# A two-layer attention and expert kernel: key storage, projection order, list prefetch and gate steps rearranged

### What is the reference?

```python
# attention: 8 heads of two halves (hd 8), causal, B=4, S=1024
q = (x @ Wq.T) * scaling;  k = x @ Wk.T;  v = x @ Wv.T
attn = softmax(q k^T + causal)
w = attn[:, :, 0] - lam * attn[:, :, 1]
o = w @ v
o = o * rsqrt(mean(o * o, axis=-1) + EPS) * (1.0 - LAMBDA_INIT)
s = o @ Wo.T
# experts: top 2 of 8, 128 -> 256 -> 128
logits = x @ router_w.T;  probs = softmax(top2(logits))
y_e = gelu(x @ w1_e.T + b1_e) @ w2_e.T + b2_e
g = silu(sum over the two experts of probs * y_e)
x = x + s * g
```

### What does the change do?

The keys are stored once for each part (3 instead of 6 slots), and each load of keys is three DMAs that repeat the parts on chip. The last four projection groups are done between expert steps (after quads 1, 3, 5 and 7) in other banks, and the list ring has five buffers. The store of Y goes to ScalarE's queue. In the second attention, fetch, weighting, mix, tanh and gate are steps of the plan; the two weightings are done by ScalarE, and the row of x is fetched by the sync engine. `proj_bank(f, k)` gives banks 2, 3, 4 to the first four groups and 1, 7, 1 to the last.

```diff
-QPART = [0, 0, 0, 1, 2, 1]
-KPART = [1, 2, 0, 0, 0, 1]
-QRUNS = [(0, 0, 3, 1), (1, 3, 2, 2), (2, 4, 1, 1)]
-KRUNS = [(0, 2, 3, 1), (1, 0, 2, 5), (2, 1, 1, 1)]
+KPART = [0, 1, 2, 0, 1, 0]
+QRUNS = [(0, 0, 3), (1, 3, 2), (2, 5, 1)]
+KRUNS = [(0, 3), (3, 2), (5, 1)]
...
+XR = 5
...
+     "av": (4.63, -1.63), "out": (2.53, 1.58), "fetch": (0.5, 0), "mix": (1.3, 0), "tanh": (2.1, 0), "gate": (2.9, 0)}]
...
+        if layer == 1:
+            fetched = add("pool", Step("fetch", u), COST["fetch"], [(last("final", u - XGR), 0)])
+            row = add("sp", Step("fetch", u), COST["row"], [(last("final", u - XGR), told)])
+            done["x", u] = row
+            weighted = add("act", Step("weigh", u), COST["weigh"], [(fetched, COST["landed"])], aimed="mix")
+            mixed = add("pool", Step("mix", u), COST["mix"], [(weighted, told)])
+            key = add("act", Step("tanh", u), COST["tanh"], [(mixed, told), (last("gate", u - 2), told)])
+            done["gate", u] = add("pool", Step("gate", u), COST["gate"], [(key, told)])
...
-        key = add("pool", Step("final", u), COST["add"], [(key, told)], 1., "out")
+        if layer == 1:
+            tasks[key].after.append((done["gate", u], told))
+        key = done["final", u] = add("pool", Step("final", u), COST["add"][layer], [(key, told), (last("x", u), 2000)], 1., "out")
...
-                eng.dma_start(to[k % 2 * HALF:k % 2 * HALF + ROWS, b % 2, :, :].rearrange("r p t -> r (p t)"),
-                              src[b][:, k % 2].rearrange("s d p t -> s d (p t)")).then_inc(kv_in[b % 2], 16)
+                for s0, parts in KRUNS:
+                    row = k % 2 * HALF + s0 * DH
+                    eng.dma_start(to[row:row + parts * DH, b % 2, :, :].rearrange("r p t -> r (p t)"),
+                                  src[b][0:parts, k % 2].rearrange("s d p t -> s d (p t)")).then_inc(kv_in[b % 2], 16)
...
-                            for part, s0, ns, step in KRUNS:
-                                slots = slice(s0, s0 + step * (ns - 1) + 1, step)
-                                sp.dma_start(to[b][slots, :, :, :, at].rearrange("s h d p t -> (h d p) s t"),
-                                             PARTS[:, c, part, v + 1, None, lo:GROUP].broadcast_to([P, ns, GROUP - lo])).then_inc(qk_stored[c], 16)
+                            sp.dma_start(to[b][:, :, :, :, at].rearrange("s h d p t -> (h d p) s t"),
+                                         PARTS[:, c, :, v + 1, lo:GROUP]).then_inc(qk_stored[c], 16)
...
+                        sp.dma_start(k_dram[b][:, :, :, :, span].rearrange("s h d p t -> (h d p) s t"), PARTS[:, c, :, 1, :])\
+                          .then_inc(qk_stored[c], 16)
 
...
-                        if q >= 3:
-                            sp.wait_ge(xs_psum, q - 2)
+                        if q >= XR:
+                            sp.wait_ge(xs_psum, q - XR + 1)
                         size = quad_size(q)
-                        sp.dma_start(XS[:, q % 3, 0:size, :], xs_dram[c].rearrange("(s p) d -> p s d", p=P)[:, 4 * i:4 * i + size, :])\
-                          .then_inc(xs_in[q % 3], 16)
...
 
                     for to, src in loads:
                         sp.dma_start(to, src).then_inc(route_in, 16)
                     load_chunk(sp, 1)
-                    for to, src in expert_loads:
-                        sp.dma_start(to, src).then_inc(expert_in, 16)
                     sp.wait_ge(v_ones, 1)
-                    for f in range(GROUPS):
+                    for f in range(CG):
                         store_v(f)
...
-                            for q in range(3):
-                                load_slots(q)
+                        if f == 1:
+                            for to, src in expert_loads:
+                                sp.dma_start(to, src).then_inc(expert_in, 16)
...
                     for q in range(CHUNKS * QUADS):
-                        store_y(q)
-                        if q + 3 < CHUNKS * QUADS:
-                            load_slots(q + 3)
+                        load_slots(q)
+                        if q - 6 in projected:
+                            store_v(projected[q - 6])
+                            store_qk(projected[q - 6])
...
-                    for f in range(CG, GROUPS):
-                        values(f)
-                        first_part(f)
-                        if f > CG:
-                            second_part(f - 1)
-                    second_part(GROUPS - 1)
-                    first_loads_of_attention()
...
+                                if k == 2 and q >= 2:
+                                    store_y(q - 2)
+                            if q in projected:
+                                first_part(projected[q])
+                            if q - 1 in projected:
+                                values(projected[q - 1])
+                                second_part(projected[q - 1])
+                            if q == 1:
+                                first_loads_of_attention()
+                    for q in range(CHUNKS * QUADS - 2, CHUNKS * QUADS):
+                        store_y(q)
...
                     def turn_slots(q):
-                        pe.wait_ge(xs_in[q % 3], 16 * (q // 3 + 1))
-                        if q >= 2:
-                            pe.wait_ge(xs_ready, q - 1)
+                        pe.wait_ge(xs_in[q % XR], 16 * (q // XR + 1))
+                        if q:
+                            pe.wait_ge(xs_ready, q)
                         for k in range(quad_size(q)):
-                            last = pe.transpose(bank[:, XB + q % 2, k * P:(k + 1) * P], XS[:, q % 3, k, :], eye[:, :])
+                            last = pe.transpose(bank[:, XB, k * P:(k + 1) * P], XS[:, q % XR, k, :], eye[:, :])
                         last.then_inc(xs_psum, 1)
...
                     def result(q, k, s, e):
                         pe.wait_ge(hid_ready, s + 1)
-                        if s >= 3:
-                            pe.wait_ge(y_ready, s - 2)
+                        if s >= 2:
+                            pe.wait_ge(y_ready, s - 1)
                         for h in range(2):
-                            last = pe.matmul(bank[:, YB + s % 3, 0:P], HM[:, s % 3, h, :],
+                            last = pe.matmul(bank[:, YB + s % 2, 0:P], HM[:, s % 3, h, :],
...
                     places(1)
-                    for f in range(CG, GROUPS):
-                        project(f)
...
+                            if q in projected:
+                                project_qk(projected[q])
+                            if q - 1 in projected:
+                                project_v(projected[q - 1])
...
+                                if q - 1 in projected and k == 0:
+                                    take(projected[q - 1])
+                                if q - 1 in projected and k == 2:
+                                    second_rest(projected[q - 1])
+                                if q - 2 in projected and k == 2:
+                                    third_part(projected[q - 2])
...
+                        if it.kind == "fetch":
+                            if u >= XGR:
+                                sp.wait_ge(final_done, units_before + u - XGR + 1)
+                            if u:
+                                sp.wait_ge(x_in, 16 * u)
+                            sp.dma_start(XG[:, u % XGR, 0, :], x_v[row_of(u)]).then_inc(x_in, 16)
...
-                        pool.dma_start(XG[:, r, 0, :], x_v[tile]).then_inc(xg_in[r], 16)
...
                     def mix(u):
 
-                        r, tile = u % XGR, row_of(u)
-                        pool.wait_ge(xg_in[r], 48 * (u // XGR + 1))
-                        pool.tensor_scalar(XG[:, r, 1, :], XG[:, r, 1, :], PW[:, 0, tile:tile + 1], None, ALU.mult)
-                        pool.tensor_scalar(XG[:, r, 2, :], XG[:, r, 2, :], PW[:, 1, tile:tile + 1], None, ALU.mult)
-                        pool.drain()
+                        r = u % XGR
+                        pool.wait_ge(weighed, u + 1)
                         pool.tensor_tensor(XG[:, r, 1, :], XG[:, r, 1, :], XG[:, r, 2, :], ALU.add).then_inc(z_ready, 1)
...
-                            if layer == 1 and u == 1:
-                                mix(0)
-                                mix(1)
+                        elif it.kind == "fetch":
+                            load_xg(u)
+                        elif it.kind == "mix":
+                            mix(u)
+                        elif it.kind == "gate":
+                            gate(u)
                         elif it.kind == "orms":
...
-                            if layer == 1:
-                                if u + 1 < UNITS:
-                                    gate(u + 1)
-                                if u + XGR < UNITS:
-                                    load_xg(u + XGR)
-                                if u + 2 < UNITS:
```

(92 more changed lines are left out.)

50 lines of the change are left out of this document (19 added, 31 removed).

### What did one profiled run look like?

One profiled execution on the slowest core, in us unless ns is written; L12 is line 12 of the kernel. 1 busy time (PEld: TensorE's weight loads), 2 busy tenths in 40 slices (PEclk: granted clock), 3 DMA queues, 4 the chain that ended last, 5 costly groups with the idle time before them and its releaser, 6 DMA issues. The chain is left out here.

```text
span 2097.6 us, 78405 instructions
## 1 busy us (share of the span) xinstructions
PE 1644.0 (78%) x33422; PEld 1280.9 (61%) x33422; DVE 1304.7 (62%) x1809; ACT 1157.3 (55%) x1468; POOL 1269.5 (61%) x1632
## 2 busy tenths in 40 slices
PE   6886899989989999899977452666777687687885
PEld 4665777777777787777765331666455454454554
DVE  6543787776777777777863352222866675676772
ACT  2332587777877677777865212222355455455554
POOL 4745599977998779878955543000445455455555
PEclk9998899999999999999997665778789798898898
DMA  3474133323232232222220547122121120121100
GB/s 107 145 201 138 31 93 87 89 69 91 76 92 81 74 95 82 67 80 61 75 78 34 176 126 211 52 58 55 45 52 28 39 59 21 39 59 25 26 24 12
DMA packets 196590, 160.21 MB, mean 76 GB/s; under 512 B 94107, under 2 KB 185254, under 8 KB 190742
## 3 DMA queue, kind: packets, MB, share of 16 engines
q1 hardware_dynamic: 178550, 115.47, 19.2%
q10 hardware_dynamic: 9616, 21.89, 4.2%
q0 software_dynamic: 8080, 17.84, 3.1%
HBM read 98.91 MB, written 55.44 MB: 74 GB/s over the span
## 5 line engine op out<-in xcount | busy, mean ns | idle before, releaser
L1813 ACT ACTIVATE a_EX<-bank 128x1024 f32<-128x1024 f32 x624 | 615.1, 1025 | 317.1 <-PE bank L1627 244.2
L1944 DVE TENSOR_TENSOR a_PM<-bank,a_PM 128x1024 f32<-128x1024 f32 x336 | 401.1, 1221 | 143.4 <-PE bank L1627 132.2
L1744 POOL TENSOR_TENSOR a_SN<-a_SN,a_MB 128x1024 f32<-128x1024 f32 x176 | 420.7, 2426 | 50.2 <-DMA a_MB<-m_dram 49.5
L1967 DVE TENSOR_REDUCE a_M<-bank 128x2 f32<-128x1024 f32 (+3 forms) x304 | 340.7, 1164 | 122.0 <-PE bank L1640 72.6
L1907 PE MATMUL bank<-a_EX,VV 128*32 128x128 f32 x9984 | 378.3, 294 | 6.9 <-issue 5.0
L1907 PEld LDWEIGHTS bank<-a_EX,VV 128*32 128x32 f32 x9984 | 280.4, 117 | 60.0 <-issue 30.5
L1627 PE MATMUL bank<-QS,KS 51*128 51x128 bf16 (+1 forms) x4992 | 240.1, 232 | 85.7 <-DMA QS<-a_MP 23.3
L1627 PEld LDWEIGHTS bank<-QS,KS 51*128 51x128 bf16 (+1 forms) x4992 | 162.4, 101 | 175.7 <-issue 53.1
L1809 ACT ACTIVATE a_SN<-bank 128x1024 f32<-128x1024 f32 x176 | 176.9, 1024 | 61.9 <-PE bank L1606 60.6
L1817 ACT ACTIVATE a_SN<-a_SN 128x1024 f32<-128x1024 f32 x176 | 185.1, 1058 | 35.6 <-POOL a_SN L1744 35.2
L1606 PE MATMUL bank<-QP,rel_t 112*128 112x32 bf16 x5632 | 198.7, 177 | 5.2 <-issue 5.2
(11 more groups left out here) (206 smaller groups left out, 2510.1 us busy)
## 6 DMA issues: line engine op xcount, KB each, us to landing
a_MB<-m_dram SPq DMA_DIRECT2D x32, 1024.0 KB, 5.4
QS<-q_dram SPq DMA_DIRECT2D x192, 96.0 KB, 3.0
KS<-k_dram ACTq DMA_DIRECT2D x16, 768.0 KB
q_dram<-t_PARTS SPq DMA_DIRECT2D x32, 192.0 KB, 3.3
k_dram<-t_PARTS SPq DMA_DIRECT2D x16, 384.0 KB, 2.9
QS<-a_MP SPq DMA_DIRECT2D x384, 2.0 KB
xs_dram<-bv SPq DMA_DIRECT2D x26, 192.0 KB, 5.2
KR<-kr_dram ACTq DMA_DIRECT2D x8, 576.0 KB
```

The lines of the kernel that those rows point to most:

```text
L1744: pool.tensor_tensor(near_view(sn), near_view(sn), as_near(MB[:, :, :], it.part), ALU.add)\
L1813: act.activation(as_banks(EX[:, it.need % ER[layer]], part), by_head, ACT.Exp, scale=SCALE).then_inc(act_done, 1)
L1944: dve.tensor_tensor(pm, mb.rearrange("p hh (k i) -> p hh k i", k=4), pm, ALU.max).then_inc(max_used, 1)
L1967: dve.tensor_reduce(target.rearrange("p (hh k) -> p hh k", hh=2)[:, :, p0:p0 + g], mb[:, :, 0:g * width].rearrange("p hh (k j) -> p hh k j ...
```

### What were the times without the change?

| | us |
|---|---|
| median of 3 runs (2090.11 to 2098.59) | 2090.7 |
| the profiled execution: its time / its span | 2099.42 / 2097.6 |
| PE, DVE, ACT, POOL busy in the span | 1644.0, 1304.7, 1157.3, 1269.5 |
| PE busy of 1250-1260, 1260-1270, 1270-1280 | 4.35, 0.00, 2.18 |
| ScalarE's wait for key stores ahead of the first parts, 1230-1320 | 19.4 (2 waits) |
| first GpSimd scatter of lists, first list load (start) | 1172.4, 1268.9 |
| PE, DVE, ACT, POOL busy of 1600-2000 | 301.52, 265.80, 206.62, 212.60 |
| granted TensorE clock, 1300-1350, 1350-1400, 1600-2000 (share of full) | 0.74, 0.80, 0.86 |

### Did it help?

Run time went down by 4.5%.

| | before | after |
|---|---|---|
| median, us (runs) | 2090.4 (4) | 1998.7 (1989.0 to 2001.8, 4) |
| ratio to before, 95% interval | | 0.9545 (0.9502 to 0.9588) |
| the profiled execution: its time / its span, us | 2099.4 / 2097.6 | 1989.0 / 1987.2 |

The account below looks back on a forecast made before the run. It took list loads to hold the experts and GpSimd's closed loop the second attention, with TensorE the next limit. Terms of 40, 8, 48 and 4 us made 100 less of 2090.7: 1990 us, range 1940 to 2045.

Parts of the forecast that it names:

- some 40 us less: Expert stage after the second routing: minus 35, minus 40, plus 28 and plus 10 us, summed to some 40 us less.
- The experts start earlier, minus 35 us: Experts after routing: they start near 1248 us instead of near 1280, which removes some 35 us.
- The list loads, minus 40 us of a wait of 50.1: Expert steps: five-deep load ring and Y's store on another queue take away most of TensorE's list wait, minus 40 us.
- Four projections between steps, plus 28: Expert steps: four projections added between them cost an estimated 7 us each, plus 28 us.
- shared banks, plus 10 us: Expert steps: one transpose bank and two result banks cost about 1 us at each of 20 quads, summed as plus 10.
- Start of the second attention, minus 8 us: Start of attention after the experts: planned fetches come behind the first maxima, instead of twelve loads first on GpSimd; 8 us.
- Second attention, minus 48 us: Second attention, 32 units: 2.2 us per unit leave GpSimd and the plan fills waits; 1.5 of 18.8 us per unit gained.
- Smaller key stores, minus 4 us: First projection stage: the smaller key store helps by a few us, its loads become three each; counted as 4 us.

### Why the forecast came out right, and where its steps failed

The forecast was 1990 us (1940 to 2045) and the kernel took 1998.7, 91.7 less than before where 100 was expected. The main cause of the measured gain is the supply of lists to the expert steps. With the five list buffers and the store of Y on ScalarE's queue put alone into the kernel before, it took 2028.1 us against 2086.1, so 58.0 us, and its 78 steps took 117.4 us instead of 185.7. The second cause is the planned gate: with it undone alone the changed kernel took 2028.3 us instead of 1998.7, 29.6 us, and its second attention took 568.8 us instead of 526.9. The two come to 87.6 of 91.7 us; they were taken in different kernels, so the sum is a comparison and not an account. That the forecast total is so close is in part luck: for the experts it summed up to some 40 us less, from an early start that in fact gained nothing and list waits that were worth more than it gave them, and the traces show 59.9 us less from the second routing to the last bias sum; the first attention unit came 5.8 us later where 8 us less were forecast.

- *The experts start earlier, minus 35 us: this step failed.* The first bias sum, VectorE's last operation of an expert step, did come 38.3 us sooner after the routing, but only two bias sums fall between 1240 and 1277 us, a stretch that lies beside GpSimd's scatters of the second chunk; TensorE was busy 7.5 of the 40 us from 1237 to 1277. With the projections put back ahead of the experts the kernel took 1984.8 us, 13.9 less than with them between the steps, though the intervals overlap; in its trace the last bias sum came 172.1 us after the second routing instead of 181.4. The time before the experts was not empty: it was the scatters' time too, and the projections used it no worse than the steps did. With the scatters begun later the hole moved with them (9.3 of 44 us busy) and the kernel took 1985.4 us, within the intervals the same. What makes the products' results come late there is open, and scatters alongside are not enough for it: with the projections ahead, the first three bias sums came within 5.5 us beside the last scatters, where they took 31.8 us in the changed kernel. The Trainium skill (SBUF — State Buffer, SBUF: two separate sides) describes an exclusive lock between VectorE's two-port copies and GpSimd; the trace does not show it at work, since VectorE was idle 22.8 us and GpSimd went on at 1.27 us per scatter.
- *The list loads, minus 40 us of a wait of 50.1: right mechanism, size too small.* With that part alone in the kernel before, the 78 steps took 68.3 us less. That is more than the waits, for the granted clock rose from 0.78 to 0.93 of full speed once TensorE no longer paused at each quad, and the two kinds of matmul, 354 and 333 ns before, took 300 and 289 ns; TensorE's busy time in the stretch fell from 112.9 to 89.1 us. With three buffers and the store of Y on the sync queue in the changed kernel the loss was only 26.6 us: TensorE waited 38.0 us for lists again, but the wait of 14.5 us for Y's first store was gone. That the stores of the last groups, no longer ahead of the first lists, also played a part there is argued and not shown. Ring depth and queue were not tried apart.
- *Four projections between steps, plus 28, and shared banks, plus 10 us.* Not measured apart. About 1 us at each of 20 quads, as the forecast reckoned the banks, would have been 20 us and not 10. The waits that the trace shows for them are small: TensorE's transposes waited 16.2 us for VectorE's copy, 12.6 of it in the stretch where Y's first buffer was not free, and its products 0.2 us for a result bank. What the changed kernel paid for moving them is within the failed first step. The key loads of the attention, issued behind the experts' second quad on the queue that now also stores Y, cost a wait of 14.5 us that the forecast did not have.
- *Start of the second attention, minus 8 us: failed.* From the last bias sum to the first scaled unit it took 54.8 us instead of 49.0. GpSimd did come sooner to its first split of maxima, with four fetches ahead of it instead of twelve loads: 8.3 us after the last bias sum instead of 14.3. But the first unit did not wait for that: GpSimd's last product for its norm began 44.2 us after the last bias sum instead of 43.5, and TensorE turned the result 6.8 us behind that instead of 1.7. Shortly before, until 1442.1 us, TensorE had waited 5.2 us for a load of split maxima. In the trace with the gate's steps out of the plan the stretch took 50.7 us, so most of the loss seems to go with the new order; that the wait of 5.2 us made it is not shown.
- *Second attention, minus 48 us: the sum was right, its reason half so.* The trace shows 47.4. The forecast gave the gain to the 2.2 us per unit taken off GpSimd. With both weightings back on GpSimd and the plan kept, the kernel took 2003.2 us, 4.4 more than the changed kernel (9 by the ratios to the kernel before), its second attention took 534.8 us, and the wait for the norm stayed at 34.2 us. So most of the gain comes with planning the steps and moving the row of x to the sync engine, which were not tried apart. That the norm no longer waits behind a fixed row of gate, fetch and mix is argued from the order, with the halved wait beside it; a wait of 71.5 us for the final's scaled product remains of 101.0. TensorE's granted clock rose from 0.87 to 0.92 in the stretch, and its busy time fell from 433.8 to 411.2 us for the same products. A denser expert stage ahead does not bring this about: with the gate unplanned the clock there was 0.88.
- *Smaller key stores, minus 4 us: not settled.* The first stage's last expert product came at 181.8 us instead of 182.4. In the profiled executions the first attention ended between 1131.9 and 1148.1 us among six kernels that share all code up to there, so the 7.6 us seen cannot be given to the keys.

### What carries over to other kernels?

Here a queue that stored results and loaded the next inputs into three buffers paced the whole loop. Load several blocks ahead, from a queue that does little else, and keep bulky loads off the queue whose stores free a buffer. An idle stretch of one engine is not free time for any work: ask what runs beside it. On an engine that works in order, a task called behind another is best made a step of the plan; here taking two weightings off the engine was worth far less than the new order and the moved load of x together.

### What did the runs show of the hardware?

Matmul results can reach their waiters far later than the matmuls' modelled end: 29.1 us once, beside back-to-back indirect scatters on GpSimd, in a stretch where DMA engines were busy 0.13 to 0.21 of the time. It followed the scatters when these were moved. When the projections stood ahead of the experts, the waits of this kind came to 0.7 us on VectorE and 3.3 on ScalarE, although the first steps ran beside the last scatters. The cause is open. A store of 256 KB behind seven bulky loads on one queue took 22.8 us to land; on the other queue no store took more than 2.8.
